# Graph attention heads on Trainium2: the keys product of a later head moved to the end of the step that has the head product

## The chip, the cores and the metric

One Trainium2 chip, 8 cores. Each core computes one of the 8 samples of the batch by itself; nothing is exchanged. The metric is the device time of the slowest core in microseconds.

## The reference, cut to what matters

Four graph layers run one after the other on x (8, 1024, 64), each as x = layernorm(x + layer(x)). The change lies in the third, an attention with 8 heads and an output layer:

```python
def gat_layer(x, graph, W, b):
    h = x @ W
    s = jnp.einsum('bnd,bmd->bnm', h, h) * graph
    s = jnp.where(s == 0.0, NEG_INF, s)
    a = jax.nn.softmax(s, axis=2)
    return jnp.einsum('bnm,bmd->bnd', a, h) + b
heads = jax.vmap(lambda W, b: gat_layer(flow_x, graph, W, b))(Wh, bh)
cat = jnp.moveaxis(heads, 0, 2).reshape(B, N, H * D)
x = jax.nn.leaky_relu(cat, negative_slope=0.01)
out = gat_layer(x, graph, W_out, b_out)
```

Per core N = 1024 nodes, 64 features in, 8 heads of 128, all in fp32. As h h^T = x (W W^T) x^T, a head needs x (W W^T), its "keys", of 64 features only.

## The kernel before, in words

`attention_pass` (line 408) runs twice, first for the 8 heads and then for the output layer (`out`). The heads pass works on 64 row tiles of 128 nodes, 8 for each head. Tile q of head i = q // 8 passes these stages:

- `scores` (line 450, product L461): TensorE multiplies the tile's rows of x with the keys of its head into one of two PSUM tiles `wide`. It is called for tile step + 4 in each step.
- `scaled_scores` and `shifted_scores` (L669, L676, L681): VectorE multiplies with the adjacency, masks zeros and takes off the row maximum, into one of three tiles `probs`.
- `exponentials` (L598): ScalarE.
- `turn_probs` (L473): TensorE turns the probabilities with 8 transposes into the PSUM tile `pair`. It waits for the exponentials, for ScalarE's read of the previous turned tile, and after a head product for `leaky_ready`.
- `read_turned` (L609): ScalarE copies `pair` to SBUF in two halves.
- `weigh_values` (L486): TensorE multiplies the turned probabilities of four tiles at once (a group, n) with x, in four pieces c = 0 to 3, one in each step, into PSUM `bank_u`. Piece 3 stands ahead of the scores of its step, the others behind.

Beside these, each head needs four more pieces of TensorE work in some step:

- keys (slot "keys", product L517): `a.gram[:, i, :]` (W W^T of head i, 128x128) times `xt_halves` (512 columns), a product over the full array, into PSUM `bank_m`. ScalarE copies it to `a.keys[i % 2]` (L625). The scores of head i, which begin in step 8i - 4, wait for it. The keys of head 0 are made apart (L549).
- sums (L522): the reciprocal sums, spread over partitions, into `bank_m`; step 8i + 9.
- head (`head`, line 501, product L506): head i's context times W, into `pair`, in step 8i + 12 (the last in step 67). ScalarE reads it with bias and leaky ReLU to `a.leaky` (`read_head`, L614). It is issued behind the scores and ahead of the values of that step.
- mix (L526): the head's part of the output layer's input, from `a.leaky`, into `bank_m`; step 8i + 14. ScalarE copies it (L633), GpSimd adds it up (L766).

sums, keys and mix are "slots": `head_slots` (line 394) lists them as (step, kind, head) and sorts them. They share `bank_m`, so slot m waits until ScalarE has read slot m - 1 (`slot_read`). Within a step of TensorE (loop at line 559) the order is: transposes; slots of the kinds in `full` (keys, fold); values if piece 3; scores; head product; values if another piece; slots of the kinds in `column_tiled` (sums, mix). Products with a 64-row or 64-column operand come in pairs that use the two halves of the array.

ScalarE follows the same steps one later (loop at line 646): read_head of the previous step, reads of the previous step's slots, read_turned, exponentials of step + 2, all in the order of its queue. Keys i of i >= 2 are copied only once the scores of head i - 2 are all done (line 624). Before the change keys are made in step 8i - 9: head 1 in step -1 (ahead of the loop, line 557), head 2 in step 7, heads 3 to 7 in steps 15, 23, 31, 39 and 47.

Of the kernel before, what the change touches and what calls it, by code (L numbers as in the profile page):

```python
# [393 lines left out]
def head_slots(heads):  # L394

    slots = []
    for i in range(max(heads, 1)):
        done = 8 * i + 8
        if heads:
            if i >= 1:  # L400
                slots.append((done - 17, "keys", i))
            slots += [(done + (1 if i < heads - 1 else 0), "sums", i), (done + 6, "mix", i)]
        else:
            slots += [(done, "fold", 0), (done + 4, "fold", 1)]
    return sorted(slots)


def attention_pass(nc, k, a, heads, tag, prefetch=None):
# [8 lines left out]
    H2 = N // 2  # L417
    LAST = 2 * NI - 1
    slots = head_slots(heads)
    head_steps = {} if out else {8 * i + (12 if i < NI - 1 else 11): i for i in range(NI)}  # L420
    last_step = max([slots[-1][0], *head_steps]) + 1
    keys = lambda i: a.xt_halves if out else a.keys[i % 2]
# [12 lines left out]
    input_turned, halves_act, halves_dve, input_doubled, xt_act, xt_dve = (  # L435
        sem(n) for n in ("input_turned", "halves_act", "halves_dve", "input_doubled", "xt_act", "xt_dve"))
    slot_of = {(kind, i): m for m, (_, kind, i) in enumerate(slots)}

    def at_step(step):
        return [m for m in range(len(slots)) if slots[m][0] == step]  # L440

    with nc.Block() as block:
# [6 lines left out]
        def _(pe):  # L449
            def scores(q):  # L450

                i, c = divmod(q, NC)
                if c == 0 and not out:
                    if i == 0:
                        pe.wait_ge(first_keys_read, 1)
                    else:
                        pe.wait_ge(slot_read, slot_of["keys", i] + 1)
                if q >= 2:
                    pe.wait_ge(scaled, q - 1)
                for h in range(2):  # L460
                    last = nc.tensor.matmul(half_of(k.wide[q % 2], h), a.xt[tile_of(h), c % 2, (c // 2) * P:(c // 2 + 1) * P], keys(i)[tile_of(h), :], start=True, stop=True)  # L461
                last.then_inc(scores_ready, 1)

            def turn_probs(q):

                pe.wait_ge(probs_ready, q + 1)
                if q - 1 in head_steps:
                    pe.wait_ge(leaky_ready, head_steps[q - 1] + 1)
                for h in range(2):
                    if q >= 1:  # L470
                        pe.wait_ge(turned_read, 2 * (q - 1) + h + 1)
                    for mc in range(h * G, (h + 1) * G):
                        last = nc.tensor.transpose(k.pair[:, mc * P:(mc + 1) * P], a.probs[q % 3][:, mc * P:(mc + 1) * P], k.ident[:, :])  # L473
                    last.then_inc(turned, 1)

            def weigh_values(n, piece):


                g = n % 2
                if piece == 0:  # L480
                    pe.wait_ge(turned_read, 8 * n + 8)
                    if n >= 2 and g == 0:
                        pe.wait_ge(ctx_ready, n // 2)
                for block in (2 * piece, 2 * piece + 1):
                    for t in range(2):
                        last = nc.tensor.matmul(ctx_bank(n)[tile_of(t), g * 2 * P:(g + 1) * 2 * P], values(block), a.probs_t[g][:, block, t * 2 * P:(t + 1) * 2 * P],  # L486
                                                start=block == 0, stop=block == NC - 1)
                if piece == 3:
                    last.then_inc(values_done, 1)

            def weigh_last_values(j):

                pe.wait_ge(turned_read, 8 * LAST + 4 * j + 4)
                for block in range(NC):
                    for t in range(2):
                        last = nc.tensor.matmul(ctx_bank(LAST)[tile_of(t), (2 + j) * P:(3 + j) * P], values(block), a.probs_t[LAST % 2][:, block, (2 * t + j) * P:(2 * t + j + 1) * P],
                                                start=block == 0, stop=block == NC - 1)
                if j == 1:
                    last.then_inc(values_done, 1)

            def head(i, step):

                pe.wait_ge(ctx_ready, i + 1)
                pe.wait_ge(turned_read, 2 * min(step + 1, ST))
                for t in range(2):
                    last = nc.tensor.matmul(half_of(k.pair, t), a.wh[tile_of(t), i, :], a.ctx[tile_of(t), :], start=True, stop=True)  # L506
                last.then_inc(head_done, 1)

            def slot(m):

                _, kind, i = slots[m]
                if m >= 1 and not out:
                    pe.wait_ge(slot_read, m)
                elif not out:
                    pe.wait_ge(first_keys_read, 1)
                if kind == "keys":
                    last = nc.tensor.matmul(k.bank_m, a.gram[:, i, :], a.xt_halves[:, :], start=True, stop=True)  # L517
                elif kind == "sums":
                    pe.wait_ge(rinv_ready, i + 1)
                    for j in range(G):  # L520
                        for t in range(2):
                            last = nc.tensor.matmul(k.bank_m[tile_of(t), j * P:(j + 1) * P], a.rinv[:, 2 * j + t:2 * j + t + 1].broadcast_to([P, F]), k.ident[:, :], start=True, stop=True)  # L522
                elif kind == "mix":
                    pe.wait_ge(leaky_ready, i + 1)
                    for t in range(2):
                        last = nc.tensor.matmul(k.bank_m[tile_of(t), :], a.wo[:, i, :], half_of(a.leaky, t), start=True, stop=True)  # L526
                else:
                    pe.wait_ge(ctx_ready, i + 1)
                    pe.wait_ge(scaled, ST)
                    for j in (2 * i, 2 * i + 1):  # L530
                        last = nc.tensor.transpose(k.wide[i][:, (j % 2) * P:(j % 2 + 1) * P], a.ctx[:, j * P:(j + 1) * P], k.ident[:, :])
                last.then_inc(slot_done, 1)

            full, column_tiled = ("keys", "fold"), ("sums", "mix")
            def double_input(t):

                for c in range(t, NC, 2):
                    for half in range(2):
                        last = nc.tensor.matmul(k.wide[1][tile_of(half), t * H2 + c // 2 * P:t * H2 + (c // 2 + 1) * P], k.xn[:, c, 0, :], k.ident[:, :], start=True, stop=True)
                last.then_inc(input_doubled, 1)  # L540
# [18 lines left out]
            for step in range(last_step):  # L559
                n, c = divmod(step - G, G)  # L560
                live = 0 <= n < LAST
                if step < ST:
                    turn_probs(step)
                for m in at_step(step):
                    if slots[m][1] in full:
                        slot(m)
                if live and c == 3:
                    weigh_values(n, c)
                if step + 4 < ST:
                    scores(step + 4)  # L570
                if step in head_steps:
                    head(head_steps[step], step)
                if live and c < 3:
                    weigh_values(n, c)
                for m in at_step(step):
                    if slots[m][1] in column_tiled:
                        slot(m)
                if step in (ST - 1, ST):
                    weigh_last_values(step - ST + 1)
# [768 lines left out]
```

## Time and profile before

| | us |
|---|---|
| median of 3 runs | 521.65 |
| the three runs | 519.12, 521.65, 532.84 |
| profiled execution | 520.86 |
| its span, slowest core (7) | 518.9 |
| spans of the eight cores | 506.8 to 518.9 |

The profile is one execution on the slowest core. Times of instructions are counted from the start of the span. PE is TensorE (PEld its weight loads), DVE VectorE, ACT ScalarE, POOL GpSimd. fp32 products appear as two records each. "[0.87 <-x]" behind an instruction is the time that its engine stood idle before it, and what ended that. The heads pass lies between about 94 and 337 us.

### The profile page before, as it was taken

To read this page: it belongs to the slowest core of one execution; us is meant where nothing else is said; L and a number is where in the kernel's file an instruction comes from. 1 tells how busy PE (TensorE), PEld (TensorE's weight loads), DVE (VectorE), ACT (ScalarE), POOL (GpSimd) and SP (SyncE) were. 2 spreads that over 40 slices of the span, in tenths; PEclk is the share of its full clock that TensorE was granted. 3 is DMA by queue.
4 is the path that set the end of the run, shared out by engine and by line. 5 is a ranking of instruction groups with operands and counts; after the bars stand their busy time and mean duration, and the time that the engine had idled before them with its cause. 6 is when DMAs were issued, how large, how long until landed. Compare 5 with 4: busy or idle time off the path is not lost. (4 is left out here: it accounts for less than half of the span.)

```text
span 518.9 us, 6753 instructions; the slowest of 8 cores (506.8 to 518.9 us)
## 1 busy us (share of the span) xinstructions
PE 444.0 (86%) x2558; PEld 221.2 (43%) x2558; DVE 382.5 (74%) x516; ACT 282.3 (54%) x431; POOL 90.4 (17%) x52
## 2 busy tenths in 40 slices
PE   4699588869999999999999998886867779999981
PEld 1334344435545545454545454623653432343321
DVE  0008875699997888897898887049565899899975
ACT  1000111377867677677767677407632396889832
POOL 1000000000000000000000000000002277899940
PEclk9889888999999999999999999969978899999997
DMA  7969300400000000000000000000004000000000
GB/s 231 245 118 253 138 7 0 163 1 1 1 1 1 1 0 1 2 1 1 1 0 1 2 1 1 1 0 1 0 1 162 2 0 0 2 0 2 0 0 20
DMA packets 13615, 17.70 MB, mean 34 GB/s; under 512 B 8960, under 2 KB 10240, under 8 KB 13456
## 3 DMA queue, kind: packets, MB, share of 16 engines
q1 hardware_dynamic: 13584, 17.28, 12.0%
q8 instruction: 20, 0.33, 0.3%
q14 instruction: 11, 0.09, 0.1%
HBM read 17.02 MB, written 0.26 MB: 33 GB/s over the span
## 5 line engine op out<-in xcount | busy, mean ns | idle before, releaser
L598 ACT ACTIVATE l_probs<-l_probs,l_neg_max 128x1024 f32<-128x1024 f32 x72 | 82.8, 1150 | 34.8 <-DVE l_neg_max L681 34.8
L669 DVE TENSOR_TENSOR l_scaled_scores<-wide,adj_rows 128x1024 f32<-128x1024 f32 x72 | 87.9, 1221 | 17.0 <-PE wide L461 16.2
L609 ACT ACTIVATE l_probs_t<-pair 128x512 f32<-128x512 f32 x144 | 77.9, 592 | 31.5 <-PE pair L473 31.3
L473 PE MATMUL pair<-ident,l_probs 128*128 128x128 f32 x576 | 78.2, 279 | 17.4 <-ACT l_probs_t L609 8.7
L681 DVE CUSTOM_DVE_ANT_0 l_probs<-l_scaled_scores,l_probs 128x1024 f32<-128x1024 f32 x72 | 87.5, 1216 | 0.1
L473 PEld LDWEIGHTS pair<-ident,l_probs 128*128 128x128 f32 x576 | 61.6, 140 | 56.5 <-ACT l_probs L598 31.3
L461 PE MATMUL wide<-l_keys,l_xt 64*128 64x512 f32 x256 | 72.0, 640 | 0.2 <-DVE l_scaled_scores L669 0.2
L486 PE MATMUL spare<-l_probs_t,xn 128*64 128x256 f32 x480 | 65.0, 392 | 0.0
L676 DVE TENSOR_SCALAR l_probs<-l_scaled_scores 128x1024 f32<-128x1024 f32 x72 | 53.0, 736 | 8.0 <-PE pair L473 7.6
L486 PEld LDWEIGHTS spare<-l_probs_t,xn 128*64 128x64 f32 x480 | 29.1, 136 | 47.6 <-issue 33.7
L1143 DVE SCALAR_TENSOR_TENSOR adj_rows<-l_hT,l_agg_e,wide 128x1024 f32<-128x1024 f32 x32 | 40.8, 1277 | 2.5 <-PE wide L932 1.7
L1040 ACT ACTIVATE adj_rows<-adj_rows,l_nagg_e 128x1024 f32<-128x1024 f32 x32 | 36.7, 1146 | 8.2 <-DVE adj_rows L1143 7.6
L766 POOL TENSOR_TENSOR l_h2t<-l_h2t,l_mix_part 128x512 f32<-128x512 f32 x6 | 7.6, 1268 | 165.5 <-ACT l_mix_part L633 165.5
L356 ACT ACT_TABLE_LOAD x4 | 5.1, 1283 | 49.5 <-PEq L90 36.4
L1088 POOL TENSOR_TENSOR adj_rows<-adj_rows,l_leaky 128x1024 f32<-128x1024 f32 x11 | 26.7, 2430 | 9.2 <-ACT l_leaky L1042 8.0
L932 PE MATMUL wide<-l_c_s,l_pick 128*128 128x512 f32 x64 | 23.2, 444 | 3.5 <-DVE l_beta_tanh L1204 1.3
L461 PEld LDWEIGHTS wide<-l_keys,l_xt 64*128 64x128 f32 x256 | 19.3, 184 | 15.6 <-issue 13.3
L932 PE MATMUL wide<-l_beta_s,l_pick 128*128 128x512 f32 x64 | 23.5, 455 | 2.8 <-DVE adj_rows L1143 2.7
L1088 POOL TENSOR_TENSOR adj_rows<-adj_rows,l_masked 128x1024 f32<-128x1024 f32 x10 | 23.9, 2390 | 5.7 <-ACT l_masked L1042 4.2
L1088 POOL TENSOR_TENSOR adj_rows<-adj_rows,l_alphaT 128x1024 f32<-128x1024 f32 x10 | 23.9, 2391 | 4.1 <-DVE l_beta_tanh L1204 1.4
L932 PEld LDWEIGHTS wide<-l_beta_s,l_pick 128*128 128x128 f32 x64 | 10.1, 196 | 27.5 <-DVE adj_rows L1143 22.1
L1204 DVE TENSOR_TENSOR l_weighted<-adj_rows,wide 128x1024 f32<-128x1024 f32 x16 | 19.4, 1214 | 1.3 <-issue 0.8
(267 smaller groups left out, 553.8 us busy)
## 6 DMA issues: line engine op xcount, KB each, us to landing
adjT<-in_adjT SPq DMA_DIRECT2D x8, 512.0 KB, 9.7
adj_rows<-in_adj SPq DMA_DIRECT2D x8, 512.0 KB, 10.4
adjT_early<-in_adjT SPq DMA_DIRECT2D x1, 2048.0 KB, 9.1
l_adjT_late<-in_adjT SPq DMA_DIRECT2D x1, 2048.0 KB, 8.3
l_w_raw<-in_weight SPq DMA_DIRECT2D x2, 768.0 KB, 18.4
l_whT<-in_WhT SPq DMA_DIRECT2D x2, 256.0 KB, 20.1
l_wh<-in_Wh SPq DMA_DIRECT2D x2, 256.0 KB, 5.1
l_maskT<-in_HT SPq DMA_DIRECT2D x2, 256.0 KB, 4.0
```

The lines of the kernel that those rows point to most:

```text
L461: last = nc.tensor.matmul(half_of(k.wide[q % 2], h), a.xt[tile_of(h), c % 2, (c // 2) * P:(c // 2 + 1) * P], keys(i)[tile_of(h), :], start ...
L473: last = nc.tensor.transpose(k.pair[:, mc * P:(mc + 1) * P], a.probs[q % 3][:, mc * P:(mc + 1) * P], k.ident[:, :])
L486: last = nc.tensor.matmul(ctx_bank(n)[tile_of(t), g * 2 * P:(g + 1) * 2 * P], values(block), a.probs_t[g][:, block, t * 2 * P:(t + 1) * 2 ...
L598: nc.scalar.activation(a.probs[q % 3][:, :], a.probs[q % 3][:, :], ACT.Exp, bias=a.neg_max[:, col:col + 1], scale=-1.0, accum_out=a.sums[: ...
L609: nc.scalar.activation(a.probs_t[n % 2][:, h * G:(h + 1) * G, turned_columns(c)], turned_block[:, h * G:(h + 1) * G, :], ACT.Copy).then_in ...
L669: nc.vector.tensor_tensor(by_parity(a.scaled_scores[q % 2][:, :]), by_parity(k.wide[q % 2][:, :]), adj_by_parity(q % NC), ALU.mult).then_i ...
L676: nc.vector.tensor_scalar(a.probs[q % 3][:, :], a.scaled_scores[q % 2][:, :], 0.0, MASKED, ALU.is_equal, ALU.mult).then_inc(filled, 1)
L681: nc.vector.tensor_tensor_reduce(out=a.probs[q % 3][:, :], in0=a.scaled_scores[q % 2][:, :], in1=a.probs[q % 3][:, :], scale=-1.0, scalar= ...
L932: last = nc.tensor.matmul(half(rows_of[kind, e], h), both, half(src, h), start=True, stop=True)
L1040: nc.scalar.activation(r_t[e % 3], w_t[e % 3], ACT.Relu, bias=nagg_e[:, e:e + 1], scale=-1.0).then_inc(r_done, 1)
L1088: nc.gpsimd.tensor_tensor(u_t[e % 2], r_t[e % 3], e_t[e % 3], ALU.add).then_inc(u_done, 1)
L1143: nc.vector.scalar_tensor_tensor(out=w_t[e % 3], in0=hT[:, :], scalar=agg_e[:, e:e + 1], in1=rows_of["beta", e][:, :], op0=ALU.subtract, o ...
```

## The change

The keys slot of head i >= 2 moves from step 8i - 9 to step 8i - 12, that is head 2 from step 7 to step 4, and heads 3 to 7 from steps 15, 23, 31, 39, 47 to steps 12, 20, 28, 36, 44, which have the head products of heads 0 to 4. Head 1 stays ahead of the loop. Within its step the keys product is now issued behind the scores, the head product and the values, together with the slots of the other kinds. ScalarE's read of the keys moves with it: in step 13 it stands behind the read of the head product and ahead of the read of the turned probabilities. In the order of the slots keys i + 3 now comes before mix i.

```diff
@@ -398,7 +398,7 @@
             if i >= 1:
-                slots.append((done - 17, "keys", i))
+                slots.append((done - 20 if i >= 2 else -1, "keys", i))
             slots += [(done + (1 if i < heads - 1 else 0), "sums", i), (done + 6, "mix", i)]
@@ -531,7 +531,6 @@
-            full, column_tiled = ("keys", "fold"), ("sums", "mix")
@@ -562,7 +561,7 @@
                 for m in at_step(step):
-                    if slots[m][1] in full:
+                    if slots[m][1] == "fold":
                         slot(m)
@@ -573,7 +572,7 @@
                 for m in at_step(step):
-                    if slots[m][1] in column_tiled:
+                    if slots[m][1] in ("sums", "mix", "keys"):
                         slot(m)
```

## Rows read from the trace of the kernel before

**Rows 1.** the page: busy time by engine, granted clock in 40 slices
```profile
PE 444.0 (86%) x2558; PEld 221.2 (43%) x2558; DVE 382.5 (74%) x516; ACT 282.3 (54%) x431; POOL 90.4 (17%) x52
...
PEclk9889888999999999999999999969978899999997
```

**Rows 2.** 94 to 337, core 7: length, busy us (count) by engine, PEclk, DMA
```profile
94.00:337.00 243.00, 228.98 (x1552) 123.11 (x1552) 199.21 (x274) 165.93 (x289) 8.22 (x7) 1.00 0.03 10
```

**Rows 3.** who waited for whom: us in total, times, longest us
```profile
DVE l_scaled_scores L669 <- PE wide L461: 16.2, 21, 3.4
...
PE pair L473 <- ACT l_probs_t L609: 8.7, 10, 1.3
...
PE pair L473 <- issue: 6.1, 7, 0.9
```

**Rows 4.** timeline, step 11: start us, us, engine line, [idle before]
```profile
139.86 1.09 PE L473 MATMUL pair<-ident,l_probs 128*128 128x128 f32 x8
...
140.88 1.08 PE L486 MATMUL spare<-l_probs_t,xn 128*64 128x256 f32 x8
...
142.95 1.09 PE L473 MATMUL pair<-ident,l_probs 128*128 128x128 f32 x8
```

**Rows 5.** timeline, step 15, which has a keys product (head 3)
```profile
154.98 1.09 PE L473 MATMUL pair<-ident,l_probs 128*128 128x128 f32 x8
...
155.80 0.30 PEld L517 LDWEIGHTS spare<-l_xt_halves,l_gram 128*128 128x128 f32 x2
...
156.86 1.08 PE L486 MATMUL spare<-l_probs_t,xn 128*64 128x256 f32 x8
...
158.93 1.09 PE L473 MATMUL pair<-ident,l_probs 128*128 128x128 f32 x8
159.05 1.23 DVE L669 TENSOR_TENSOR l_scaled_scores<-wide,adj_rows 128x1024 f32<-128x1024 f32 x1 [2.14 <-PE wide L461]
```

**Rows 6.** timeline, step 12, head product 0; last row: head 4
```profile
144.94 1.13 PE L506 MATMUL pair<-l_ctx,l_wh 64*128 64x512 f32 x4
...
146.00 1.08 PE L486 MATMUL spare<-l_probs_t,xn 128*64 128x256 f32 x8
...
146.76 1.09 ACT L614 ACTIVATE l_leaky<-pair,l_bh 128x1024 f32<-128x1024 f32 x1
...
147.95 1.06 PE L473 MATMUL pair<-ident,l_probs 128*128 128x128 f32 x8 [0.87 <-issue]
...
148.62 1.09 ACT L609 ACTIVATE l_probs_t<-pair 128x512 f32<-128x512 f32 x2 [0.76 <-PE pair L473]
...
151.02 1.09 PE L473 MATMUL pair<-ident,l_probs 128*128 128x128 f32 x8
...
264.91 1.06 PE L473 MATMUL pair<-ident,l_probs 128*128 128x128 f32 x8 [0.87 <-issue]
```

**Rows 7.** line L517, keys products: count, ns min/median/max, first and last start
```profile
L517 PE MATMUL spare<-l_xt_halves,l_gram x14: 592/594/697, 99.6 to 273.3; 128*128 128x512 f32 x14
```

**Rows 8.** timeline, keys product 1 ahead of the loop, and its read
```profile
99.57 1.13 PE L517 MATMUL spare<-l_xt_halves,l_gram 128*128 128x512 f32 x2
...
100.74 0.60 ACT L625 ACTIVATE l_keys<-spare 128x512 f32<-128x512 f32 x1 [3.40 <-PE spare L517]
```

**Rows 9.** timeline, the transposes of steps 4 and 5
```profile
116.48 1.06 PE L473 MATMUL pair<-ident,l_probs 128*128 128x128 f32 x8 [0.76 <-ACT l_probs_t L609]
...
119.54 1.09 PE L473 MATMUL pair<-ident,l_probs 128*128 128x128 f32 x8
```

**Rows 10.** spans, clocks; line L506 (head products) on core 4, then 7
```profile
core 4: 512.2 us, clock 0.969
...
core 7: 518.9 us, clock 0.953
...
L506 PE MATMUL pair<-l_ctx,l_wh x32: 589/625/693, 144.1 to 334.4; 64*128 64x512 f32 x32
...
L506 PE MATMUL pair<-l_ctx,l_wh x32: 589/625/693, 144.9 to 335.2; 64*128 64x512 f32 x32
```

## The prediction

> **What bounds the kernel now.** I began with the page: TensorE (PE) is busy 86% of the span, VectorE (DVE) 74%, ScalarE (ACT) 54% [rows 1]. The change touches only the pass over the attention heads, so the next view was that stretch alone, 94 to 337 us: PE 229.0 of 243 us (94%), DVE 199.2 (82%), ACT 165.9 (68%), granted clock 1.00, the upper of its two levels, 2.4 GHz [rows 2]. The reader is to see there that PE is nearly full and the other two are not. The view of who waited for whom says the same from the other side: in 16.2 us DVE waited for the scores of PE, while PE, before its transposes, has two notable idle groups, one of 7 times 0.87 (6.1 us in all) and one of 10 with 8.7 us, which lies largely in the ramp of the pass [rows 3].
>
> Then the timeline. A step without extra work runs from transposes to transposes in 142.95 - 139.86 = 3.09 us, with PE never idle [rows 4]. A step that also has a keys product runs from 154.98 to 158.93 = 3.95 us [rows 5], so one keys product costs 0.86 us of PE, and here all of it is on the path. The step with the head product runs from 142.95 to 147.95 = 5.00 us, although the head product itself adds about 1.0: PE has finished its values at about 147.0 and stands still for 0.87 us until 147.95, because the next transposes overwrite the PSUM tile that ACT is still reading (l_leaky, 146.76 to 147.85) [rows 4, 6]. The page calls this "issue"; the release at 147.85 and the start at 147.95 say what it really is. It comes 7 times (heads 0 to 6), and its places are strictly periodic: the first such transposes start at 147.95, the fifth at 264.91, so 29.24 us per head [rows 6]. So the heads pass is a PE sum of 28.37 us per head and a hole of 0.87.
>
> **The change part by part.** There are 7 keys products ahead of heads 1 to 7 (14 records, as each product is two passes) besides the very first one [rows 7]. The one of head 1 stays where it is, before the loop. Six move, three steps earlier and from behind the transposes to the end of their step.
>
> Keys of heads 3 to 7 (five of them) leave steps 15, 23, 31, 39 and 47 and go to steps 12, 20, 28, 36 and 44, the steps of the head products 0 to 4. Taken out: 5 x 0.86 = 4.30 us of PE on the path. Nothing else is late in the steps they leave: the scores come 0.86 us sooner, and DVE, which stood idle for 2.14 us before them, is served earlier [rows 5]; the transposes' data (exponentials) are ready, as PE runs without waiting there. Put in: the hole is 0.87 us. The values of step 12 start at 146.00 and take 1.02 to the next instruction (values at 140.88, started 1.02 after the transposes at 139.86, show the same pace of a change of phase) [rows 4, 6], so the keys product starts at 147.01. How long it keeps PE there no row shows. From below it is 0.82 (in step 15 keys weights load at 155.80, 0.82 after the transposes start, which is the pace of one full-array piece after another); from above 1.13, the length of the record pair of keys 1, which stands behind a product of another shape [rows 5, 8]. I take 0.86, the step difference, which is the nearest: 147.87. The transposes are released by ACT at 147.85 and started at 147.95 anyway, so nothing overhangs. With 1.13 they start at 148.14, 0.2 us late, and the gain per head falls from 0.86 to 0.66, 3.3 us in all. The cover is ACT's read of the head, 1.09 us; were it gone, the product would cost 0.86 as now, and the gain would be 0.
>
> A sentence beside it: the Trainium skill (TensorEngine Tiling, Key Properties) says that a change of tiling mode drains the array, which speaks against a full-array product right behind column-tiled values. The trace shows such changes at about 0.16 us each (1.02 against the 0.86 of the keys step), but as full-array transposes follow, the change is only paid earlier; by the rule read at its worst, one more drain of 0.16 per head, the product would end at 148.03, 0.08 late, and the sum would be 3.9 instead of 4.3 us.
>
> ACT. The keys read (0.60 us [rows 8]) now stands between the head read and the read of the turned probabilities, in one queue. ACT is free at 147.85. For keys 1 the read began 1.17 us after the product (99.57 to 100.74) [rows 8], so here 147.01 + 1.17 = 148.18, end 148.78, and the turned read starts at about 148.84 instead of 148.62: 0.22 us late. Behind it in ACT's queue are the second turned read and the exponential of step 15, for which PE waits first at step 14, at 151.02 [rows 6]; the first half is read by 149.45, so some 1.5 us are to spare, and the cost is 0. Its worst case, the whole delay on PE, is 5 x 0.22 = 1.1 us. The Trainium skill (TensorE: Matmul & The Clock Gate, Architectural detail) calls ACT's queue strictly first in, first out, which is why this wait holds what is behind it; by the rule without the slack the gain would be 3.2, by the row's slack it stays.
>
> Keys of head 2 go from step 7 to step 4. There is no head product in step 4: 0.86 out, 0.86 in. Could the ramp hide it? The PE idle of 0.76 lies before the transposes of step 4 (116.48), and from there to the next (119.54) PE takes 3.06 us with no hole [rows 9], so I take 0. Ends: 0.76 gained, if the pipeline settles differently; 0.2 lost, if the read delays an ACT that still paces the ramp.
>
> Left as they are: the holes of heads 5 and 6 (steps 52 and 60), for which no keys product is left, 2 x 0.87 us. The keys buffer to be overwritten was last read by the scores issued one step before, so the read does not wait for it; PSUM's bank was freed two steps before by the sums read; sums, mix and GpSimd's additions keep their steps. No DMA is issued or moved.
>
> Sum: 520.86 us (the profiled execution; its span 518.9) - 4.30 = 516.6 us. Against the median of the runs, 521.65, the same step gives 517.35; the other undisturbed run, 519.12, gives 514.8.
>
> **The rivals.**
> *A, partly filled.* The product runs over the hole, or ACT's delay reaches PE. For it: no row shows a full product between column-tiled values and transposes, and the hole is just as long as the product (0.87 against 0.86). Against: the paces above. Gain 3.2 us: 517.7.
>
> *B, nothing gained.* The hole isn't filled because the head step is set by a longer loop: values, DVE's context, exponential, head read. If the keys product stretches that loop elsewhere, or if the shortened step 15 only uncovers a wait for DVE, the hole wanders. For it: DVE's work is 82% and it hardly has holes in a plain step. Against: PE, not DVE, is never idle in plain steps, DVE idles 16.2 us for PE, and the heads follow each other at an even 29.24 us. Gain 0: 520.9.
>
> *C, slower.* TensorE's clock behind the heads pass. From the last head product to the end core 7 takes 518.9 - 335.2 = 183.7 us, core 4 512.2 - 334.4 = 177.8 us, with mean clocks 0.953 and 0.969 and the same program [rows 10]; the page's tenths fall to 6 and 7 there, so part of those slices ran at the lower level, 1.2 GHz, after PE had stood idle [rows 1]. All later work starts 4.3 us earlier against whatever decides the clock. If the slowest core falls as much worse again as core 7 is than core 4, 5.9 us, the sum is 520.86 - 4.3 + 5.9 = 522.5 us. It decides once the loss is over 4.3 us. Against: core 7 already has the lowest clock of the eight, and the three undisturbed times (519.1, 520.9, 521.65) differ by only 2.5 us.
>
> *D, the change does not do what it says.* Head 1's keys still stand before the loop, and only five of seven holes have a product: that is in the sum already. A gain over 7 x 0.87 = 6.1 us + 0.76 can't come from this edit, as PE's own work is unchanged: 514.0 is its floor.
>
> **How the numbers follow.** The forecast (all five hidden) 0.70, A 0.13, B 0.09, C 0.05, something outside these 0.03. Predicted 516.6. The forecast's own spread is that of the undisturbed times, 514.8 to 517.4, and half a us to each side. To hold 8 in 10 the range takes in A, most of B, and the better luck of the clock (core 4's end is 5.9 better, some half of which I allow): 513.0 to 521.0. A difference of 2% (10.4 us) is about the least that a measurement of this kernel can tell from no change, and both the floor of D and the price of C lie inside it: faster by over 2% 0.03, within 2% 0.95, slower by over 2% 0.02.
>
> **What would show it.** In the profile after: the head-step transposes of heads 0 to 4 without idle time before them and with the group "PE waits, issue" down from 7 times to 2; the keys product between values and transposes at five head steps; the period from head to head 28.4 us instead of 29.2, and the last two as before; the head pass shorter by 4.3 us; ACT's turned read after the keys read at most 0.3 us late, with no PE wait for it. Wrong would be: keys records over 1.0 us apart from the transposes behind them (A), the same period with idle time somewhere else in the head (B), or a pass shorter by 4.3 us with a span that is not (C).

## The result and the profile after

The changed kernel took 514.38 us in the median of 4 runs (513.32 to 515.38). One of the 4 runs of the kernel before, 532.84 us, fell in a second, slower state that runs on all eight cores show now and then, and is left out; the three others average 519.7. The ratio is 0.9897, 95% interval 0.9848 to 0.9946, so 5.4 us less, between 2.8 and 7.9: clear of no change, and under 2%. The profiled execution took 513.91 us, its span is 511.9 on core 0.

In the heads pass, the one stretch that the change touches, all eight cores agree. From the first transposes of x to the last head product it took 241.2 to 241.3 us before and takes 237.0 us now, 4.2 to 4.3 less. This length is called "the pass" below; it tells experiments apart that whole times cannot. On core 0 after, for instance, it runs from 92.5 to 329.5, and on core 7 before from 94.0 (third view) to 335.2 [rows 10] (line, engine, product, count, durations in ns, first and last start):

```profile
L506 PE MATMUL pair<-l_ctx,l_wh x32: 589/626/693, 143.5 to 329.5; 64*128 64x512 f32 x32
```
```profile
L543 PE MATMUL wide<-ident,xn x4: 272/273/301, 92.5 to 92.9; 128*128 128x128 f32 x4
```
```profile
L544 PE MATMUL wide<-ident,xn x4: 272/272/302, 94.0 to 94.3; 128*128 128x128 f32 x4
```

The timeline of head step 12 after, to be held against [rows 6] (start, duration, engine and line, then the idle time before):

```profile
143.51 1.13 PE L506 MATMUL pair<-l_ctx,l_wh 64*128 64x512 f32 x4
...
144.57 1.08 PE L486 MATMUL spare<-l_probs_t,xn 128*64 128x256 f32 x8
...
145.33 1.09 ACT L613 ACTIVATE l_leaky<-pair,l_bh 128x1024 f32<-128x1024 f32 x1
...
145.58 1.13 PE L517 MATMUL spare<-l_xt_halves,l_gram 128*128 128x512 f32 x2
...
146.54 1.05 PE L473 MATMUL pair<-ident,l_probs 128*128 128x128 f32 x8
146.74 0.60 ACT L624 ACTIVATE l_keys<-spare 128x512 f32<-128x512 f32 x1 [0.32 <-PE spare L517]
...
147.24 1.08 ACT L608 ACTIVATE l_probs_t<-pair 128x512 f32<-128x512 f32 x2
...
171.89 1.13 PE L506 MATMUL pair<-l_ctx,l_wh 64*128 64x512 f32 x4
```

From the head product to the transposes it is 3.03 us (143.51 to 146.54), before 3.01; the keys product now lies between them at almost no cost. From this head product to the next it is 28.38 us (143.51 to 171.89) instead of 29.24. The next view shows a hole that nothing fills, in the same trace, at head 5:

```profile
285.41 1.13 PE L506 MATMUL pair<-l_ctx,l_wh 64*128 64x512 f32 x4
285.97 0.08 DVE L680 DVE_READ_ACCUMULATOR2_ANT l_neg_max<- 128x1 f32 x1
...
286.08 1.15 ACT L597 ACTIVATE l_probs<-l_probs,l_neg_max 128x1024 f32<-128x1024 f32 x1 [0.82 <-DVE l_neg_max L680]
...
287.23 1.09 ACT L613 ACTIVATE l_leaky<-pair,l_bh 128x1024 f32<-128x1024 f32 x1
...
288.43 1.06 PE L473 MATMUL pair<-ident,l_probs 128*128 128x128 f32 x8 [0.87 <-issue]
```

And who waited for whom: the group of 7 holes [rows 3] is down to 2, and DVE's wait for scores from 16.2 to 11.9 us, 4.3 less.

```profile
DVE l_scaled_scores L668 <- PE wide L461: 11.9, 21, 3.4
...
PE pair L473 <- issue: 1.7, 2, 0.9
```

Where the rest of the 5.4 us is from: in the two profiled executions the slowest core's stretch ahead of the pass went from 94.0 to 92.5 us, the pass from 241.2 to 237.0, and what is behind it from 183.7 (core 7 before) to 182.4 (core 0 after), together 7.0. The 2.8 outside the pass lie in code that the change leaves alone, and no run ties them to it. Both stretches differ among cores of one execution by as much: after, 87.1 to 95.0 ahead of the pass and 177.9 to 182.4 behind it.

### The profile page after: what moved, and what is told of

Same layout as the page of the kernel before. It is cut to its first block and busy times, and to the rows that moved or that the text cites. A ratio compares the mean times of both kernels' runs of the same rounds, so it can differ in the third digit from the quotient of the medians.

```text
span 511.9 us, 6753 instructions; the slowest of 8 cores (503.5 to 511.9 us)
## 1 busy us (share of the span) xinstructions
PE 438.9 (86%) x2558; PEld 217.9 (43%) x2558; DVE 382.6 (75%) x516; ACT 282.4 (55%) x431; POOL 90.0 (18%) x52
## 3 DMA queue, kind: packets, MB, share of 16 engines
q1 hardware_dynamic: 13584, 17.28, 11.9%
## 5 line engine op out<-in xcount | busy, mean ns | idle before, releaser
L668 DVE TENSOR_TENSOR l_scaled_scores<-wide,adj_rows 128x1024 f32<-128x1024 f32 x72 | 87.9, 1220 | 12.7 <-PE wide L461 11.9
```

Of the source, the lines that this page charges most:

```text
L668: nc.vector.tensor_tensor(by_parity(a.scaled_scores[q % 2][:, :]), by_parity(k.wide[q % 2][:, :]), adj_by_parity(q % NC), ALU.mult).then_i ...
```

## The experiments

**Keys in the new steps, but ahead of scores and head product.**

```diff
-                    if slots[m][1] == "fold":
+                    if slots[m][1] in ("keys", "fold"):
...
-                    if slots[m][1] in ("sums", "mix", "keys"):
+                    if slots[m][1] in ("sums", "mix"):
```

> The kernel after, but its keys products (in the new steps) are issued right behind the transposes, ahead of the scores and the head product. Measure: the heads pass from its first product (the transposes of x) to the last head product, 241.2 us before, 237.0 after, the same on all cores. Theory (the product must stand behind the head product to fill the hole): the hole of 0.87 is back at 7 places and the pass takes 241.2 us. Rival (it is the step, or the order against mix, that matters): 237.0.

Measured: 237.6 to 237.7 us. Neither number was met; the rival's is nearer. The timeline of step 12:

```profile
144.55 1.15 ACT L597 ACTIVATE l_probs<-l_probs,l_neg_max 128x1024 f32<-128x1024 f32 x1 [0.82 <-DVE l_neg_max L680]
144.74 1.02 PE L506 MATMUL pair<-l_ctx,l_wh 64*128 64x512 f32 x4
...
145.81 1.11 ACT L613 ACTIVATE l_leaky<-pair,l_bh 128x1024 f32<-128x1024 f32 x1
...
147.03 1.06 PE L473 MATMUL pair<-ident,l_probs 128*128 128x128 f32 x8 [0.25 <-issue]
```

The head product came later, but ACT's read of it began 1.07 us behind it (144.74 to 145.81) instead of 1.82 before [rows 6], because ACT was in an exponential until then in both. My theory of what ends the hole fell here; the later experiments test another.

**Keys in the old steps, at their end.**

```diff
-                slots.append((done - 20 if i >= 2 else -1, "keys", i))
+                slots.append((done - 17, "keys", i))
```

> The kernel after with the keys products in their old steps, but at the end of these steps, behind the scores. Theory: no head product is near, nothing is hidden, and the order of tiling modes does not matter: 241.2 us for the pass, 7 holes of 0.87. Rival (part of the gain comes from the new neighbours, fewer changes of tiling mode): about 0.16 less for each of six products, 240.2 us.

Measured: 241.5 us, 7 holes of 0.87. Without a head step near, nothing is gained; the new place even costs 0.3 in all for six products. Whether its new neighbours are the cause was not shown.

**Keys cut short, in both kernels.**

```diff
-                    last = nc.tensor.matmul(k.bank_m, a.gram[:, i, :], a.xt_halves[:, :], start=True, stop=True)
+                    own = 64 if i >= 3 else H2
+                    last = nc.tensor.matmul(k.bank_m[:, 0:own], a.gram[:, i, :], a.xt_halves[:, 0:own], start=True, stop=True)
```

> The kernel after with the keys products of heads 3 to 7 cut to 64 of their 512 columns (7/8 of these products is left out; the reads stay). Theory (they lie wholly in the hole): the pass stays at 237.0 us, and the hole shows again, 0.7 to 0.8 us wide. Rival (PE's sum still counts them): 5 x 0.75 = 3.8 less, 233.2 us.

> The kernel before with the keys products of heads 3 to 7 cut to 64 of their 512 columns (7/8 of these products is left out). Theory (before the change they were wholly on the path): 241.2 - 5 x 0.75 = 237.4 us for the pass, holes unchanged at 7 x 0.87. Rival (they were partly hidden there too, and the gain has another source): 239 us or more.

Measured: 236.9 to 237.0 us in the kernel after, 237.7 to 237.8 in the kernel before. Seven eighths of five products are worth nothing after and 3.5 us (0.70 each) before: what the change moved was on the path and is off it. After, the hole shows again, as 0.51 us and not 0.7 to 0.8, as the two records of the short product span 0.43 us:

```profile
144.41 0.43 PE L518 MATMUL spare<-l_xt_halves,l_gram 128*128 128x64 f32 x2
...
145.36 1.06 PE L473 MATMUL pair<-ident,l_probs 128*128 128x128 f32 x8 [0.51 <-issue]
```

**Keys made twice, and keys read twice.**

```diff
-                    last = nc.tensor.matmul(k.bank_m, a.gram[:, i, :], a.xt_halves[:, :], start=True, stop=True)
+                    for _ in range(2 if i >= 3 else 1):
+                        last = nc.tensor.matmul(k.bank_m, a.gram[:, i, :], a.xt_halves[:, :], start=True, stop=True)
```
```diff
+                    if i >= 3:
+                        nc.scalar.activation(a.scratch[:, i - 3, :], k.bank_m, ACT.Copy)
                     nc.scalar.activation(a.keys[i % 2][:, :], k.bank_m, ACT.Copy).then_inc(slot_read, 1)
...
+        a.scratch = sb("l2_scratch", [P, 5, 512])
```

> The kernel after with the keys product of heads 3 to 7 made twice in a row in its hole. Theory (the hole of 0.87 is just full with one): the second costs 0.86 each, 237.0 + 4.3 = 241.3 us for the pass; as ACT's read and the turned read behind it also start 0.86 later, up to 0.3 more for each if that delay reached PE, 242.8. Rival (room is left in the hole, because a longer chain through ACT sets the transposes): clearly under 4 us more.

> The kernel after with a second read of the keys by ACT (0.6 us, into a tile that nobody uses) ahead of the first, for heads 3 to 7; the turned read behind it starts some 0.5 to 0.6 us later. Theory (ACT has about 1.5 us to spare there): the pass stays at 237.0 us. Rival A of the prediction (ACT's delay reaches PE): 5 x 0.5 to 0.6 more, 239.5 to 240 us.

Measured: 241.2 to 241.3 us for the second product, about 0.85 each, so the hole is just full with one. 236.9 to 237.0 for the second read: ACT's slack is there, and the loss of rival A by way of ACT's delay is not.

**Other work in the holes.** In the kernel before for all heads, in the kernel after for steps 52 and 60 alone:

```diff
-                if live and c < 3:
+                if live and c < 3 and not (c == 1 and step - 1 in head_steps):
                     weigh_values(n, c)
+                if live and c == 0 and step in head_steps:
+                    weigh_values(n, 1)
```

> The kernel before, with the holes filled by something else: in all seven head steps the values' piece 1 of the next step is issued behind piece 0, and the next step has none. Theory (any product that waits for nothing fills the hole): 0.86 lies in the hole and about 0.17 for a change of tiling mode is saved, so 7 x 1.03 = 7.2 less, 234.0 us for the pass; without the mode change 235.2. Rival (only the keys fitted; values drawn ahead make PE wait for ACT or DVE in the short step behind): 238 us or more. In time 0.986 of before by the theory.

> The kernel after, with the two holes that have no keys product (heads 5 and 6) filled by values' piece 1 of the next step. Theory: 2 x 1.03 = 2.1 less than after, 234.9 us for the pass, no hole left. Rival: under 1 us less.

Measured: 234.5 to 234.6 us (ratio to before 0.9901, interval 0.9861 to 0.9941) and 235.3 to 235.4 us (0.9898, 0.9865 to 0.9931). The head step of head 0 in the first of the two, on core 1:

```profile
146.01 1.95 PE L486 MATMUL spare<-l_probs_t,xn 128*64 128x256 f32 x16
147.97 1.06 PE L473 MATMUL pair<-ident,l_probs 128*128 128x128 f32 x8
```

The holes fill with values as well as with keys, 6.7 less than before and 1.7 less than after. Of what is missing to the theory's 7.2 and 2.1, most lies at one place: behind the hole of head 6, step 61 is left with neither scores nor values, and the transposes of step 62 wait 0.34 us for ACT's read of the turned probabilities.

**All values in pairs** (the kernel before; pieces 2 and 3 also together):

```diff
                 if live and c == 3:
+                    if not out:
+                        weigh_values(n, 2)
                     weigh_values(n, c)
...
-                if live and c < 3:
+                if live and (c < 3 if out else c == 0):
                     weigh_values(n, c)
+                if live and c == 0 and not out:
+                    weigh_values(n, 1)
```

> The kernel before (keys in their old place) with the values of every group issued in pairs: pieces 0 and 1 in the step of piece 0 (which is the head step), pieces 2 and 3 in the step of piece 3, for all 15 groups of the heads pass. Theory (PE's sum with holes sets the pass): the 7 holes are filled as with the values alone (234.5 us measured), and 23 more pairs save a change of tiling mode of about 0.16 each, 3.7 less: 230.8 us, 0.980 of before. Rival (the short steps outrun DVE, 2.88 us a step, and PE waits there for exponentials): 234 us or more.

Measured: 235.6 to 235.7 us (0.9883, 0.9801 to 0.9965): worse than pairs in the head steps alone. The rival's number came, but not its wait: TensorE's matmuls wait for exponentials once, for 1.3 us, as in the kernel before. One new wait shows in the timeline of core 0: the keys product needs the PSUM tile that ACT has yet to read for mix, and ACT does an exponential first:

```profile
145.88 1.15 ACT L602 ACTIVATE l_probs<-l_probs,l_neg_max 128x1024 f32<-128x1024 f32 x1 [0.72 <-DVE l_neg_max L685]
...
146.46 1.09 PE L473 MATMUL pair<-ident,l_probs 128*128 128x128 f32 x8
...
147.03 0.58 ACT L637 ACTIVATE l_mix_part<-spare 128x512 f32<-128x512 f32 x1
...
147.66 0.30 PEld L517 LDWEIGHTS spare<-l_xt_halves,l_gram 128*128 128x128 f32 x2 [0.34 <-ACT l_mix_part L637]
```

This wait comes 5 times, 1.8 us in all. The other 3.0 us of the miss were not taken apart by a run; that the mix and sums products no longer follow values of their own shape is one candidate.

**ACT reads the head ahead of the exponential** (the kernel before):

```diff
-                if step - 1 in head_steps:
+                if step - 1 in head_steps and step > ST:
                     read_head(head_steps[step - 1])
...
                 if step < ST:
                     read_turned(step)
+                if step in head_steps and step < ST:
+                    read_head(head_steps[step])
                 if step + 2 < ST:
                     exponentials(step + 2)
```

> The kernel before with one change on ACT: the read of the head product stands ahead of the exponential of step + 2 instead of behind it. Since keys issued ahead of the head product filled most of the hole as well (237.6 us), the new theory is: the end of the hole is set by a chain outside PE's step, VectorE's row maximum, then this exponential, then the head read, which begins when the exponential ends and not when the head product does. Then the head read starts 1.17 after the head product, 0.65 earlier, holes shrink from 0.87 to about 0.2, and the pass takes 241.2 - 7 x 0.65 = 236.7 us. Rival (the head read follows the head product, as the prediction put it): holes stay 0.87, 241.2 us.

Measured: 236.8 to 236.9 us, holes of 0.24, with no keys product moved.

```profile
145.10 1.13 PE L506 MATMUL pair<-l_ctx,l_wh 64*128 64x512 f32 x4
...
146.26 1.12 ACT L614 ACTIVATE l_leaky<-pair,l_bh 128x1024 f32<-128x1024 f32 x1 [1.31 <-PE pair L506]
147.28 1.14 ACT L598 ACTIVATE l_probs<-l_probs,l_neg_max 128x1024 f32<-128x1024 f32 x1
...
147.48 1.06 PE L473 MATMUL pair<-ident,l_probs 128*128 128x128 f32 x8 [0.24 <-issue]
```

Here the read starts 1.16 us after the head product, where it took 1.82 before (144.94 to 146.76, [rows 6]).

**Keys a step ahead of the head step:**

```diff
-                slots.append((done - 20 if i >= 2 else -1, "keys", i))
+                slots.append(((-1, 4)[i - 1] if i < 3 else done - 21, "keys", i))
```

> The kernel after with the keys products of heads 3 to 7 one step earlier, at the end of the step ahead of the head step (behind its values and scores), so a whole step away from the hole. New theory (the hole's end is set by the chain of values' last piece, DVE and the exponential, all of which go on meanwhile, so PE work anywhere between them and the hole is hidden): holes of about 0.25 as with keys ahead of the head product, pass 237.6 us. Rival (only work in the head step itself is hidden): holes of 0.87, 241.2 us.

Measured: 238.3 to 238.4 us, holes of 0.24 at the five heads. Most of a product is hidden a whole step ahead of the hole. That it is 0.8 more than expected fits that the head product now comes late enough to set ACT's read itself:

```profile
148.27 1.12 ACT L613 ACTIVATE l_leaky<-pair,l_bh 128x1024 f32<-128x1024 f32 x1 [0.15 <-PE pair L506]
...
149.49 1.06 PE L473 MATMUL pair<-ident,l_probs 128*128 128x128 f32 x8 [0.24 <-issue]
```

**Values in the holes and keys 2 in the ramp**, the version that the others point to (values as above):

```diff
-                slots.append((done - 17, "keys", i))
+                slots.append((3 if i == 2 else done - 17, "keys", i))
...
-                    if slots[m][1] in full:
+                    if slots[m][1] in full and slots[m] != (3, "keys", 2):
...
-                    if slots[m][1] in column_tiled:
+                    if slots[m][1] in column_tiled or slots[m] == (3, "keys", 2):
```

> The kernel before with values' piece 1 in the seven holes (234.5 us for the pass) and the keys product of head 2 moved from step 7 to the end of step 3, where PE stands idle for 0.76 us in the ramp of the pass. Theory (PE idle before the transposes of step 4 takes it, 0.86 removed from step 7, but ACT's read of 0.6 stands ahead of a turned read that is late there): 0.5 less, 234.0 us. Rival (ACT paces the ramp, its 0.6 more is paid in full): no gain, 234.3 to 234.6. In time 0.986 of before.

Measured: 233.9 to 234.0 us for the pass, 3.0 less than the kernel after. The ratio of the times to before is 0.9814 (interval 0.976 to 0.9868): faster than before, though whether by more than 2% stays open. The keys product lies in the idle time ahead of the transposes of step 4 [rows 9], which start without any now:

```profile
113.92 1.12 PE L517 MATMUL spare<-l_xt_halves,l_gram 128*128 128x512 f32 x2
...
114.89 1.04 PE L473 MATMUL pair<-ident,l_probs 128*128 128x128 f32 x8
```

## Why the prediction was right, and where not

**The gain of the pass: right in size.** 5 x 0.86 = 4.30 was forecast and 4.2 to 4.3 measured, the period of the heads fell to the 28.4 us foretold, and the group of 7 holes to 2. Removal: the short keys in the kernel before show that the product was on the path. Cover: the short keys in the kernel after show that it is off it, the double ones that nothing more fits.

**The whole time: forecast 516.6, measured 514.38.** The gain is 5.4 us instead of 4.3, and the interval holds both. The forecast was 2.2 us too high. About half of that is where the sum started: at 520.86, one execution, while the kernel before averages 519.7 in the comparison above. The other half is what the sum left out, the stretches ahead of and behind the pass, which vary without the change and differed by 2.8 us in the two profiled executions. The stated range of 513.0 to 521.0 held the outcomes of rivals A and B (517.7 and 520.9) as well, so that the time fell inside says little for the mechanism; the pass and the experiments say it. The floor of rival D, 514.0, was wrong for the same reason: two of four runs lie under it, as it was worked out as if these stretches stood still.

**What ends the hole: incomplete.** The prediction had the transposes wait for ACT's head read, which holds, and took from it that the product must lie behind the head product to be covered by this read of 1.09 us. But ACT starts the read late: it does an exponential first, released by VectorE's row maximum (286.08 to 287.23 in the hole of head 5 above). Of the hole of 0.87, 0.24 remains when the read follows the head product at once, and 0.63 comes from ACT's order. Work behind the head product uses both, work ahead of it mostly the second (237.6 and 238.4 us), and a change of ACT's order alone takes away the second (236.8 us). Rival B's "longer loop" was thus real in its last part, from the row maximum over the exponential to the head read, but its conclusion, no gain, was not: nothing in it waits for a keys product that stands behind the head product.

**A reading of [rows 3] was wrong.** The 10 waits with 8.7 us, put down largely to the ramp of the pass, and the 16.2 us of DVE are counted over the whole execution. Within 94 to 337 us they are 4 waits with 3.6 us and 20 with 12.8. No term of the sum used them.

**ACT's delay: sign right, size too large.** The keys read began 1.16 us after the product (1.17 forecast), the turned read 3.73 us after the head product instead of 3.68, so 0.05 late and not 0.22; neighbouring reads overlap (146.74 to 147.24 for one of 0.60). With the second read the turned read was 0.5 later still, and that cost nothing. (What waits at 151.02 is step 14, for this turned read and not for the exponential of step 15; there is slack by either reading.) ACT's order decided something at another place: in the hole of head 5 the head read began at 287.23, behind the exponential, 1.82 us after the head product, where 1.16 was enough once it stood first. The Trainium skill (TensorE: Matmul & The Clock Gate, Architectural detail) calls ACT's queue strictly first in, first out, and the trace agrees.

**Change of tiling mode: no loss of the size feared.** The transposes came 3.03 instead of 3.01 us after the head product, so the worst case that the prediction priced, a gain of 3.9 us, did not come about. The product itself was under-sized: from its start to that of the transposes it is 0.96 us (145.58 to 146.54), not 0.86, and it still fits, as ACT's read ended only at 146.42. Elsewhere the neighbours may matter: values beside values gained 6.7 us, more than the 6.1 that seven holes can give, and keys behind scores cost 0.3. That both are changes of mode fits, but no run shows it.

**Keys of head 2: right at nothing,** as the pass is 5 and not 6 products shorter; one step earlier, and beside filled holes, it gained 0.6 us in the last experiment (234.5 to 233.9).

**Rivals A and C.** A did not come: no wait of PE for ACT's delayed read, and none with a second read. C did not either, though its price is real: what stands behind the pass took 177.7 to 185.9 us on the cores of these runs with unchanged code.

## What to carry to other kernels

When an engine stands still in each round for a buffer, ask what its reader was doing before the read, not only how long the read is: of the hole here, 0.24 us went back to the read itself and 0.63 to the order of the reader's queue. A hole at a full engine is worth what can be put into it, up to its length, and here both pieces tried filled it, keys and values, as neither waits for anything; shrink the piece to see that it costs nothing, double it to see that the hole is full. For gains under 1% compare the stretch that the change touches, core by core; here it repeats to 0.1 us, where whole times of one kernel spread by 2 to 7.

## What the runs showed of the hardware

I had not expected how much unchanged code spreads among cores of one execution. In the last experiment the pass was 233.9 to 234.0 us on all eight cores, while core 4 took 184.8 us behind it and core 5 178.0, with mean granted clocks of 0.951 and 0.965:

```profile
core 4: 511.0 us, clock 0.951
core 5: 500.3 us, clock 0.965
```

Their granted clocks from 330 to 420 us are 0.90 and 0.94. That the clock is the whole cause was not shown by a run.
